# Adjacency loaded and gathered in halves of destination tokens, in a kernel of two graph layers and two expert layers

## The edit

The adjacency of a graph is still loaded in two pieces of 512 KB. A piece was two source tiles with all 512 destinations (one run of 4 KB in each partition); it is now all four source tiles with 256 destinations (four runs of 1 KB in each partition). The gather, before in three calls of 4, 4 and 8 products, is now two calls of 8 products, each for two destination tiles over all four source tiles. Each call now waits for the projected values of both halves and for its own piece of the adjacency. In TensorE's order, the router product of A's first half now stands ahead of B's gather instead of after its first 4 products. The attention of the second graph layer waits for both pieces.

```diff
         def load_adj(eng, g, h):
-            at = slice(h * HT, (h + 1) * HT)
-            load(eng, adj[g][:, at], adj_d[g][:, at], adj_in[h][g])
+            at = slice(h * HN, (h + 1) * HN)
+            load(eng, adj[g][:, :, at], adj_d[g][:, :, at], adj_in[h][g])
...
-            def gather0(g, part):
+            def gather0(g, h):
                 need("pool_set", pool_set, POOL_SET)
-                need(f"ysb_ok{g}", ysb_ok[g], min(part + 1, HALVES))
-                need(f"adj_in{g}{min(part, 1)}", adj_in[min(part, 1)][g], 16)
-                sources = (range(0, HT), range(HT, NT), range(NT))[part]
-                for t in range(HT) if part < 2 else range(HT, NT):
-                    for k in sources:
+                need(f"ysb_ok{g}", ysb_ok[g], HALVES)
+                eng.wait_ge(adj_in[h][g], 16)
+                for t in range(h * HT, (h + 1) * HT):
+                    for k in range(NT):
                         last = mm(tiles[g][:, t, 0:D + 1], adj[g][:, k, t * P:(t + 1) * P], vals[g][:, k, :],
                                   start=(k == 0 and t % HT == 0), stop=(k == NT - 1), skip_group_check=True)
-                if part:
-                    last.then_inc(agg0_ps[g], 1)
+                last.then_inc(agg0_ps[g], 1)
...
             gather0(A, 0)
             gather0(A, 1)
-            gather0(A, 2)
...
             turn(1, A, 0)
+            route0(A, 0)
             gather0(B, 0)
-            route0(A, 0)
             gather0(B, 1)
-            gather0(B, 2)
             turn_choice0(A, 0)
...
             def attention(g, j):
-                need(f"adj_in{g}{j // HT}", adj_in[j // HT][g], 16)
+                for h in range(HALVES):
+                    need(f"adj_in{g}{h}", adj_in[h][g], 16)
```

## What the kernel has to compute

```
x: (16, 512, 128) f32, adj: (16, 512, 512) f32, 16 graphs of 512 tokens
x = x + relu(concat[n, (adj / rowsum(adj)) @ n] @ W + b)      n = layernorm(x)     graph layer 0
x = x + top-1 of 32 experts (128 -> 32 -> 128) of layernorm(x)                     expert layer 0
x = x + normalized(sigmoid(s1 + s2) * adj * masks) @ h        h = layernorm(x) @ W' + b'
x = x + top-2 of 8 experts (128 -> 256 -> 128) of layernorm(x)                     expert layer 1
```

## The kernel as it stood

| what | value |
|---|---|
| median of 3 runs | 129.6 us (129.31 to 129.95) |
| span of the profiled execution (core 0, the slowest) | 129.7 us |
| spans of the cores 0 to 7 | 129.7, 128.3, 127.6, 127.1, 127.4, 127.3, 127.9, 128.1 us |
| mean granted TensorE clock of cores 0 and 1 | 0.987, 1.000 |
| granted clock of core 0 from 19 to 22, 22 to 24, 24 to 26, 26 to 28 us | 1.00, 0.51, 0.64, 1.00 |
| granted clock of core 1 in the same stretches | 1.00 in all |
| TensorE matmul / VectorE / ScalarE busy, share of the span | 93% / 62% / 50% |
| TensorE of core 0 waited for adjacency of B / of A | 1.1 us / 0.3 us |
| adjacency of B, issue to landing on core 0, two loads | 10.3 and 12.7 us |
| x of B, issue to landing on core 0, median | 8.9 us |

### One profiled run, no edit

One profiled execution on the slowest core, in us unless ns is written; L12 is line 12 of the kernel. 1 busy time (PEld: TensorE's weight loads), 2 busy tenths in 40 slices (PEclk: granted clock), 3 DMA queues, 4 the chain that ended last, 5 costly groups with the idle time before them and its releaser, 6 DMA issues.

```text
span 129.7 us, 2472 instructions; the slowest of 8 cores (127.1 to 129.7 us)
## 1 busy us (share of the span) xinstructions
PE 120.8 (93%) x900; PEld 109.6 (84%) x901; DVE 80.9 (62%) x338; ACT 64.8 (50%) x118; POOL 20.7 (16%) x41
## 2 busy tenths in 40 slices
PE   5689776999999999999999999999999999999991
PEld 2178556989999997999998979998999999999990
DVE  0726979639879567729888637639947665333342
ACT  4031432068835456832877459994652662446420
POOL 5301242742002320002340200000400200000000
PEclk9999998599999999999999999999999999999999
DMA  3889999910000000000000000000000110000002
GB/s 104 229 162 289 334 309 316 316 66 0 0 5 0 0 3 5 0 0 3 0 5 0 0 0 0 5 0 0 0 0 0 45 44 0 0 0 5 0 0 81
DMA packets 3035, 7.53 MB, mean 58 GB/s; under 512 B 464, under 2 KB 1744, under 8 KB 2768
## 3 DMA queue, kind: packets, MB, share of 16 engines
q1 hardware_dynamic: 2736, 7.12, 18.2%
q10 hardware_dynamic: 288, 0.26, 0.6%
HBM read 6.86 MB, written 0.52 MB: 57 GB/s over the span
## 4 chain that ended last, share of the span: by engine, by line
PE 80%; DMA 10%; SPq 6%; issue 1%; ACT 0%; DVE 0%; DVEq 0%; ACTq 0%
PE wide_a L450 11%; PE wide_b L450 11%; DMA adj_b<-in_adj 10%; PE up L327 10%; PE up L329 9%; PE up L328 9%; SPq L220 6%; PE wide_b L434 6%; PE wide_a L434 6%; PE wide_b L371 4%; PE wide_b L492 3%; PE wide_a L492 3%; PE up L423 3%; PE wide_a L477 1%; PE up L450 1%; PE wide_b L477 1%
## 5 line engine op out<-in xcount | busy, mean ns | idle before, releaser
L789 ACT ACTIVATE hid<-up,later 128x256 f32<-128x256 f32 (+1 forms) x64 | 36.2, 579 | 32.4 <-PE up L329 21.7
L450 PEld LDWEIGHTS wide_a<-raw_dn,hid 128*128 128x128 f32 x128 | 16.3, 192 | 1.3 <-issue 0.5
L450 PE MATMUL wide_a<-raw_dn,hid 128*128 128x128 f32 x128 | 17.0, 276 | 0.0
L450 PEld LDWEIGHTS wide_b<-raw_dn,hid 128*128 128x128 f32 x120 | 15.5, 191 | 1.2 <-issue 0.2
L1104 DVE SCALAR_TENSOR_TENSOR xs_b<-wide_b,wsel_b,xs_b 128x128 f32<-128x128 f32 x30 | 8.5, 344 | 12.2 <-PE wide_b L450 12.2
L450 PE MATMUL wide_b<-raw_dn,hid 128*128 128x128 f32 x120 | 16.0, 276 | 0.0
L1104 DVE SCALAR_TENSOR_TENSOR xs_a<-wide_a,wsel_a,xs_a 128x128 f32<-128x128 f32 x32 | 9.1, 344 | 6.5 <-PE wide_a L450 6.5
L273 POOL TENSOR_TENSOR rstd_a<-var_a,half 128x2 f32<-128x2 f32 x8 | 6.8, 844 | 33.3 <-DVE var_a L946 33.1
L273 POOL TENSOR_TENSOR rstd_b<-var_b,half 128x2 f32<-128x2 f32 x8 | 6.1, 763 | 36.6 <-DVE var_b L946 36.6
L434 PE MATMUL wide_b<-raw_0dn,hid 128*128 128x128 f32 x64 | 9.9, 278 | 0.0
L434 PE MATMUL wide_a<-raw_0dn,hid 128*128 128x128 f32 x64 | 9.9, 278 | 0.0
(11 more groups left out here) (228 smaller groups left out, 256.3 us busy)
## 6 DMA issues: line engine op xcount, KB each, us to landing
adj_a<-in_adj SPq DMA_DIRECT2D x2, 512.0 KB, 7.4
adj_b<-in_adj SPq DMA_DIRECT2D x2, 512.0 KB, 11.5
raw_up<-in_w1up SPq DMA_DIRECT2D x1, 1024.0 KB, 15.5
raw_dn<-in_w1dn SPq DMA_DIRECT2D x1, 1024.0 KB, 18.1
raw_0up<-in_w0up SPq DMA_DIRECT2D x1, 512.0 KB, 9.9
raw_0dn<-in_w0dn SPq DMA_DIRECT2D x1, 512.0 KB, 9.9
later<-in_later SPq DMA_DIRECT2D x1, 471.0 KB, 13.1
consts<-in_consts SPq DMA_DIRECT2D x1, 288.0 KB, 8.8
```

The source lines that it names most:

```text
L450: return mm(summed_in(g, u // PER_E1, t), hid[:, n % HELD, at], raw_dn[:, u * D:(u + 1) * D], start=start, stop=stop, skip_group_check=True)
L789: act(hid[:, n % HELD, at], up[n % 2][:, at], func, bias=col(bias, u, u + 1)).then_inc(hid_ok, 1)
```

## A guess before measuring

TensorE, busy 93% of the span, was taken as the bound. Core 0 gains 2.1 us to 127.6; core 1, 128.3 plus a 0.6 us hole, ends last near 128.9; forecast 128.8 us, range 127.8 to 130.7.

## Measured

The edit cost 0.74% of the run time.

| what | before | changed |
|---|---|---|
| median, first set of runs (7 each) | 129.67 us | 130.76 us |
| ratio changed to before, first set | | 1.0074, 95% interval 1.0051 to 1.0097 |
| median, second set of runs (17 and 7) | 129.78 us | 130.78 us |
| ratio changed to before, second set | | 1.0069, interval 1.0045 to 1.0094 |
| mean of all core spans, second set | 127.5 us | 128.3 us |

The means of core spans leave out, in every kernel, an execution over 1.5% longer than the fastest of the same kernel: one in each set of the changed kernel. The change costs 0.7%, about 1 us; the forecast was a gain of 0.8 us. In every run the time lies 1.7 to 1.9 us above the longest core span: a run of 130.29 us has a longest span of 128.5 us.

What follows compares the result with a forecast made beforehand.

Steps and rivals of the forecast that it cites:

- the base: Core 0, slowest: gather waits 1.09 us for B's second piece, products run near half clock; ends 24.3 instead of 26.4, 2.1 us gained.
- a core without a stall: Core 1, its adjacency in time, gains nothing and loses about 0.6 us: 128.3 becomes 128.9 us, so it ends last.
- a new hole in TensorE ahead of B's gather: The router product, put ahead of B's gather, waits for its transpose to be copied from PSUM: TensorE idles about 0.64 us.
- packets of 1 KB keep the rate of an engine: Adjacency loads: four times the packets should cost transfers little, at 21 GB/s an engine against 19 for the main queue.
- A's gather starts at most some tenths later, in front of waits that absorb it: On TensorE, A's gather is delayed by some tenths of a us at most, and later waits hide that.
- strongest way to the other side: New hole and VectorE wait bring half clock in B's gather: 24 passes cost 1.64 us more, about 130.6 us; slower overall 0.29.

## Looking back

### Why the prediction was wrong

The prediction was 128.8 us, a gain of 0.8 us; measured were 130.76 us in a first set of runs, a loss of 0.74% (interval 0.51 to 0.97%), and outside the range of 127.8 to 130.7 us.

The step that failed is the base: the prediction took core 0 of one profiled execution, with a span of 129.7 us, for the kernel's usual time of 129.6 us. On that core B's gather waited for the second piece of B's adjacency and then ran at half clock, and so 2.1 us of that core's stall were counted as time to be won. A time is not a span. In the runs taken later the time lies 1.7 to 1.9 us above the longest core span, and the kernel before has a longest span of 128.2 us on the mean of 28 executions, with 3% of all core spans at 128.5 us or more. The late adjacency of B with the half clock behind it was rare and had next to no part in the 129.6 us. The forecast that a core without a stall (core 1, 128.3 us before) would end last, with a span near 128.9 us, came out in its number: the longest span of the changed kernel is 128.8 us in the first set of runs and 129.0 us in the second, on the mean. It was then set beside a time instead of a span; beside the 128.2 us it is a loss of 0.7 us. Of the 2.0 us between forecast and measurement about 1.8 us are this gap between span and time. Part of that agreement is luck. The router product alone lengthens the longest span by 0.37 us, where 0.6 us were counted, and the loads alone by 0.47 us, where nothing was counted; the two errors cancel in part.

The loss itself has two causes of about equal size, the order of the products and the loads. The first, the order, is the one that the prediction had priced, as a new hole in TensorE ahead of B's gather. The router product ahead of B's gather opens a hole of 0.56 to 0.57 us in TensorE on every core (forecast: 0.64 us), and the stretch from A's transpose to the transpose of the choice takes 5.1 us instead of 4.55 us. It stands in the chain that ends last: x of B lands, VectorE runs 7.65 us, A's transpose, then this stretch, then about 104 us in which TensorE is nearly never idle. With this one move alone the mean core span grew by 0.49 us; with it alone taken out of the changed kernel, it fell by 0.45 us, and the stretch went back to 4.55 us.

The second cause is the loads, a term that the prediction put at nothing, because packets of 1 KB keep the rate of an engine. That reading held: the same bytes took 18.5% of the engines' time and 18.2% before. The Trainium skill, DMA: Bandwidth & Descriptors, section Specifications, gives 512 B as the smallest transfer at line rate, and with runs of 1 KB the trace agrees by that share. The error is that a rate is not an issue time. A load of A's adjacency with 512 runs instead of 128 took 0.60 to 0.62 us of the SyncE queue against 0.42 to 0.43 us, and the load behind B's adjacency was held for 1.7 to 3.2 us instead of 0.4 to 0.7 us. The two pieces of x of B were issued 0.4 and 0.6 us later, the second expert layer's weights 2.4 to 2.5 us later; x of B landed 0.2 us later (standard error 0.11 us), the expert weights 0.5 to 0.6 us. ScalarE rounds those weights ahead of copies that TensorE waits for; with only the loads changed TensorE waited 0.2 to 0.9 us for such a copy on four of eight cores, but in the changed kernel on one of 16. So the cost of the loads is shown, by the kernel that changes nothing else: in the order of before they cost 0.34% (interval 0.08 to 0.60%), 0.45 us of the mean span. How it comes about in the changed kernel is shown in part only. Order and loads, 0.49 and 0.45 us alone, account for the 0.83 us that the mean span of the changed kernel is longer, with nothing left for the gather's new wait for both halves of the projected values.

"A's gather starts at most some tenths later, in front of waits that absorb it" held for most cores: on core 0 of the second set the gather starts 1.13 us after the last projection products began, instead of 0.44 us, with TensorE idle for 0.52 us. A's next transpose still followed 7.65 to 7.74 us after B's first statistics on the eight cores of the second set; in the first set it followed after 8.00 us on one core and after 9.37 us on the disturbed one. The lag stayed at about 7.65 us where the gather began before x of B was there (at 11.49 and 12.48 us on core 0 of the second set) and grew where it began later (at 12.95 and 12.74 us on the core with 8.00 us). Cores with a mean granted clock under 0.99 ran 0.6 us longer than the others in the changed kernel and 0.2 us longer in the kernel before; no run isolates why.

The prediction's strongest way to the other side, a half clock in B's gather, did not come: from 19 to 28 us the granted clock was 1.00 on all 16 cores of the two profiled executions, and the gather took 3.82 us on each. That the time came out near the 130.6 us named for it is luck: it is the longest span of 129.0 us, without any half clock, plus the 1.8 us between span and time.

### What to carry to other kernels

Before a stall in a profile is priced as a gain, see on how many cores and in how many executions it stands, and compare spans with spans: here one core's 2 us were rare, and the change that removes them gained nothing. A short product that waits for a copy belongs behind work that is ready, but early enough for its own reader; after 4 products it was free, ahead of the gather it cost 0.5 us, after 8 TensorE waited up to 0.6 us for the choice instead. Cutting a load into more runs left the transfer rate as it was here, and still delayed what was issued behind it.

### What the runs showed of the hardware

- The SyncE queue needed longer to issue a load with more runs: 0.42 to 0.43 us for 128 runs of 4 KB, 0.60 to 0.62 us for 512 runs of 1 KB, both of 512 KB. The load issued behind B's two pieces is held for 1.7 us or more in the changed kernel and for 0.4 to 0.7 us in the kernel before. Such holding is not new with runs of 1 KB: the load behind x of B took 0.5 to 2.2 us to issue in the kernel before. The Trainium skill, DMA: Bandwidth & Descriptors, section Why a DMA increments its semaphore by 16 and not by 1, says that one descriptor moves one contiguous run of the last dimension; the trace agrees, with 1,536 packets more for four loads.
- In one execution of the changed kernel, core 1 took 5.57 us for the 32 passes of A's gather, with a median of 375 ns a pass against 275 ns on core 0 and of 310 ns a weight load against 192 ns, while the granted clock is shown as 1.00 throughout. What slowed it is not in the profile.
